# The last step of the experts: both streams' rows summed by a product with the matrix of equal rows

## The diff under test

In the last step alone, the two halves are no longer fetched, added and stored one after the other. One fetch gets the output rows of all 128 slots. A transpose on TensorE puts the slots' row numbers along the columns, and VectorE builds from it a 128x128 matrix `same`, which holds the slot's gate where two slots have the same row, and 0 elsewhere. The step's result is copied from PSUM to SBUF, half by ScalarE and half by VectorE, and multiplied by this matrix, so that every slot holds the sum over both halves. VectorE adds it to the fetched rows, and one store writes 128 rows; slots with the same row write the same numbers. The row numbers and gates of the last step are loaded once more in the form of 128 slots (`info_last`). Two semaphores are merged into one (`s_cz`).

```diff
+        info_last = route(2)
+        rows_f = route(1)
+        same = hh[:, 1, 0:P]
...
             sp.dma_start(slot_info[0:HP], info_dram.rearrange("(j h p) c -> p j h c", h=2, p=HP)).then_inc(s_infoin, 16)
+            sp.dma_start(info_last, info_dram[(NTM - 1) * P:NTM * P]).then_inc(s_infoin, 16)
...
-            for j in range(NTM):
+            for j in range(NTM - 1):
...
+            ids = bass.IndirectOffsetOnAxis(ap=info_last[:, 1:2].bitcast(I32), axis=0)
+            pool.wait_ge(s_accout, 16 * 2 * (NTM - 1))
+            pl.indirect_dma_start(accb[:, 0], None, out[:, :], ids, bounds_check=N - 1, oob_is_err=False).then_inc(s_accin, 16)
+            pool.wait_ge(s_yd, 4 * (NTM - 1) + 2)
+            pool.wait_ge(s_accin, 16 * (2 * NTM - 1))
+            pl.indirect_dma_start(out[:, :], ids, accb[:, 0], None, bounds_check=N - 1, oob_is_err=False).then_inc(s_accout, 16)
+            pool.wait_ge(s_accout, 16 * (2 * NTM - 1))
...
                 h_transposes(j, b, 0)
                 if not (isinstance(j, int) and j == NTM - 1):
                     x_transposes(j + 1, 1 - b)
+                else:
+                    pe.wait_ge(s_last, 1)
+                    tp.transpose(ps[6][:, 0:P], rows_f.to_broadcast([P, P]), ident).then_inc(s_slot_xT, 1)
                 h_transposes(j, b, 1)
...
             over_tiles(pe, tile)
+            pe.wait_ge(s_last, 4)
+            for o in range(2):
+                tp.matmul(ps[7 - o][:, 0:384], same, gs[:, 1, o * 384:(o + 1) * 384], start=True, stop=True).then_inc(s_last, 1)
...
                 if not last:
                     take_x(j + 1, 1 - b)
+                else:
+                    act.wait_ge(s_h, 2 * j)
+                    act.wait_ge(s_y, j + 2)
+                    sc.activation(gs[:, 1, 0:384], ps[4][:, 0:384], ACT.Copy).then_inc(s_last, 1)
...
+            def last_rows():
+
+                dve.wait_ge(s_slot_xT, 2 * NTM + 1)
+                dv.tensor_scalar(same, ps[6][:, 0:P], rows_f[:, 0:1], info_last[:, 0:1], ALU.is_equal, ALU.mult).then_inc(s_last, 1)
+                dve.wait_ge(s_h, 2 * NTM - 2)
+                dve.wait_ge(s_y, NTM + 1)
+                dv.tensor_copy(gs[:, 1, 384:768], ps[5][:, 0:384]).then_inc(s_last, 1)
+                dve.wait_ge(s_accin, 16 * (2 * NTM - 1))
+                for o in range(2):
+                    dve.wait_ge(s_last, 5 + o)
+                    cols = accb[:, 0, o * 384:(o + 1) * 384]
+                    dv.tensor_tensor(cols, cols, ps[7 - o][:, 0:384], ALU.add).then_inc(s_yd, 1)
...
-            for j in range(NTM):
+            for j in range(NTM - 1):
                 take_h(j)
                 take_hT(j)
                 if j == 0:
-                    dve.wait_ge(s_infoin, 16)
+                    dve.wait_ge(s_infoin, 32)
+                    dv.tensor_copy(rows_f, info_last[:, 1:2].bitcast(I32)).then_inc(s_last, 1)
+                    dve.wait_ge(s_last, 1)
                 add_rows(j, 0)
                 add_rows(j, 1)
+            take_h(NTM - 1)
+            take_hT(NTM - 1)
+            last_rows()
```

More of the change, by code:

```diff
@@ L404, in gps_layer @@
         s_tabin = sem("table_read")
-        s_cz = sem("counts_cleared")
-        s_diagc = sem("self_loops")
+        s_cz = sem("counts_cleared_and_self_loops")
         s_kps = sem("k_psum")
@@ L559, in gps_layer @@
         s_yd = sem("y_added")
+        s_last = sem("last_step")
         s_fout = sem("out_rows_written")
@@ L651, in ffn_sync @@
             sp.wait_ge(s_fout, 32 * NT)
-            sp.wait_ge(s_accout, 16 * 2 * NTM)
+            sp.wait_ge(s_accout, 16 * (2 * NTM - 1))
         def ffn_pool(pool):
@@ L678, in ffn_pool @@
             pool.wait_ge(s_fout, 32 * NT)
-            pool.wait_ge(s_infoin, 16)
-            for j in range(NTM):
+            pool.wait_ge(s_infoin, 32)
+            for j in range(NTM - 1):
                 for h in range(2):
@@ L690, in ffn_pool @@
                         .then_inc(s_accout, 16)
-            pool.wait_ge(s_accout, 16 * 2 * NTM)
+            ids = bass.IndirectOffsetOnAxis(ap=info_last[:, 1:2].bitcast(I32), axis=0)
[5 more added lines that the diff above has]
+            pool.wait_ge(s_accout, 16 * (2 * NTM - 1))
         def ffn_pe(pe, xf_turn):
@@ L1847, in _ @@
             act.wait_ge(s_acc, NCH)
-            act.wait_ge(s_diagc, NT)
+            act.wait_ge(s_cz, NT + 1)
             act.wait_ge(s_qps, KD * NG)
@@ L2134, in _ @@
             for t in range(NT):
-                dv.tensor_copy(counts[0:T, t, t * T:(t + 1) * T], ident[0:T, 0:T]).then_inc(s_diagc, 1)
-            dve.wait_ge(s_diagc, NT)
+                dv.tensor_copy(counts[0:T, t, t * T:(t + 1) * T], ident[0:T, 0:T]).then_inc(s_cz, 1)
+            dve.wait_ge(s_cz, NT + 1)
             counted = [0]
```

## The program it belongs to

```python
probs = softmax(x @ router_w)                  # 8 experts
gates, idx = top_k(probs, 2)                   # each row goes to two experts
gates = gates / sum(gates)
g = silu(x @ w_gate[e]); u = x @ w_up[e]       # for each expert e
expert_out = (g * u) @ w_down[e]
routed = sum over the row's two experts of gate * expert_out
x = x + alpha * shared + (1 - alpha) * routed
```

## The kernel as it stood

| what | value |
|---|---|
| time, median of 3 runs | 1648.29 us (1644.95 to 1649.01) |
| the profiled execution's own time | 1649.6 us |
| its span in the profile | 1647.9 us |
| busy in the span: TensorE, VectorE, GpSimd | 94%, 49%, 15% |
| chain that ended last, share of line 792 (the experts' products) | 30% |
| line 792: one product of 384 columns, mean of 3312 | 488 ns |
| line 1135: one add of 64x384, mean of 92 | 610 ns |
| line 685, last six fetches; line 689, last seven stores: median from issue to landing | 3.4 us; 2.9 us |

### Its profile

One profiled execution on the slowest core, in us unless ns is written; L12 is line 12 of the kernel. 1 busy time (PEld: TensorE's weight loads), 2 busy tenths in 40 slices (PEclk: granted clock), 3 DMA queues, 4 the chain that ended last, 5 costly groups with the idle time before them and its releaser, 6 DMA issues.

```text
span 1647.9 us, 21941 instructions
## 1 busy us (share of the span) xinstructions
PE 1554.3 (94%) x8496; PEld 1032.7 (63%) x8497; DVE 811.4 (49%) x1538; ACT 335.1 (20%) x492; POOL 252.5 (15%) x236
## 2 busy tenths in 40 slices
PE   6999999999899999999979999999999999999994
PEld 4466666557779999999977555444444444444441
DVE  6546447998876899984887333111111111111111
ACT  2321112001123245560372210100000100000000
POOL 1077830000000000000000027111111111111111
PEclk9999999999999999999989999999999999999997
DMA  9900020000004535223111327925628211614315
GB/s 251 353 1 2 2 61 1 1 1 1 1 1 111 159 84 170 57 42 71 44 46 59 144 48 162 341 75 176 221 79 290 95 48 48 215 43 159 96 31 186
DMA packets 85225, 163.79 MB, mean 99 GB/s; under 512 B 18762, under 2 KB 48704, under 8 KB 84889
## 3 DMA queue, kind: packets, MB, share of 16 engines
q1 hardware_dynamic: 66759, 119.07, 22.4%
q0 software_dynamic: 12128, 23.27, 6.2%
q10 hardware_dynamic: 6258, 20.40, 4.4%
HBM read 127.75 MB, written 37.56 MB: 100 GB/s over the span
## 4 chain that ended last, share of the span: by engine, by line
PE 69%; DVE 10%; POOL 7%; DMA 6%; issue 5%; ACT 1%; DVEq 1%; ACTq 0%; SPq 0%; POOLq 0%
PE bank L792 30%; POOL slot_table L1273 7%; PE bank L1592 6%; PE bank L1630 5%; PE bank L1494 5%; PE bank L1551 3%; PE bank L702 2%; PE bank L712 2%; PE bank L730 2%; DVE arena L2353 2%; PE bank L1430 2%; PE bank L1375 2%; DVE arena L2322 2%; PE bank L1678 1%; DMA out_dram<-arena 1%
## 5 line engine op out<-in xcount | busy, mean ns | idle before, releaser
L792 PE MATMUL bank<-arena 128*64 128x384 f32 x3312 | 541.5, 488 | 0.6 <-ACT arena L860 0.6
L792 PEld LDWEIGHTS bank<-arena 128*64 128x64 f32 x3312 | 237.6, 137 | 292.8 <-issue 291.9
L1135 DVE SCALAR_TENSOR_TENSOR arena<-bank,arena 64x384 f32<-64x384 f32 x92 | 52.6, 610 | 377.7 <-DMA arena<-out_dram,arena 223.0
L1630 PE MATMUL bank<-arena 125*125 125x198 f32 (+1 forms) x1200 | 191.7, 320 | 15.5 <-DVE arena L2322 15.4
L1630 PEld LDWEIGHTS bank<-arena 125*125 125x125 f32 x1200 | 184.9, 194 | 20.1 <-DVE arena L2322 19.8
L1592 PE MATMUL bank<-arena 128*125 128x192 f32 x960 | 162.2, 326 | 3.4 <-DVE arena L2275 2.5
L1592 PEld LDWEIGHTS bank<-arena 128*125 128x125 f32 x960 | 156.0, 188 | 4.3 <-DVE arena L2275 2.8
L1273 POOL DMA_INDIRECT slot_table<-arena x80 | 110.3, 1379 | 109.1 <-issue 109.1
L2159 DVE TENSOR_TENSOR arena<-arena,bank 125x417 f32 x186 | 109.3, 588 | 27.4 <-PE bank L1430 18.9
L2353 DVE SCALAR_TENSOR_TENSOR arena<-arena 125x1250 f32<-125x1250 f32 x60 | 90.8, 1514 | 10.2 <-ACT arena L1869 10.2
L659 POOL MEMSET arena<- 1x2500 f32 x1 | 2.2, 2176 | 598.1 <-DVE arena L2305 598.1
(11 more groups left out here) (296 smaller groups left out, 1566.4 us busy)
## 6 DMA issues: line engine op xcount, KB each, us to landing
arena<-in_L_ffn_w_gate_dram SPq DMA_DIRECT2D x9, 2304.0 KB, 9.2
arena<-in_L_ffn_w_up_dram SPq DMA_DIRECT2D x9, 2304.0 KB
arena<-in_L_ffn_w_down_dram SPq DMA_DIRECT2D x9, 2304.0 KB
arena<-score_rows ACTq DMA_DIRECT2D x18, 585.9 KB
expert_in<-arena SPq DMA_DIRECT2D x23, 384.0 KB, 10.1
arena<-expert_in ACTq DMA_DIRECT2D x23, 384.0 KB, 3.7
arena<-in_L_mix_w_qkv_dram SPq DMA_DIRECT2D x2, 2304.0 KB, 18.0
xn_columns<-arena SPq DMA_DIRECT2D x1, 3750.0 KB, 14.1
```

Source lines behind the costliest of these rows:

```text
L792: ins = tp.matmul(ps[bank][HP * h:HP * h + HP, 0:384], frm[:, b, k, HP * h:HP * h + HP], ew[h][i][:, k, n * 384:(n + 1) * 384], start=(k = ...
L1630: ins = tp.matmul(ps[bank][0:T, c * width:(c + 1) * width], ptile[0:T, j % NPT, dt * T:(dt + 1) * T], values(n - first, st), start=(st == ...
```

## A guess before measuring

The prediction took the serial add, store, fetch, add, store behind the last products to bound the end. A last store 9.5 us earlier, less 3.8 us, leaves 5.7 or a little more: from 1648.3 to 1642.0 us, range 1638.0 to 1645.5.

## Measured

The edit hardly moved the run time (-0.25%).

The changed kernel took 1647.30 us (median of 20 runs, 1643.23 to 1653.23); the kernel before, in 20 runs beside it, 1651.44 us (1644.95 to 1658.94). The ratio is 0.9975, with a 95% interval of 0.9965 to 0.9986: 4.1 us faster, 2.3 to 5.8 by the interval. The profiled execution took 1649.07 us, its span is 1647.0 us.

What follows compares the result with a forecast made beforehand.

Steps and rivals of the forecast that it cites:

- The level: Whole kernel: the time before the change, taken as 1648.3 us, from which the gain was subtracted to get 1642.
- The sum's gain: End of the program: 9.5 us from the earlier last store, less 3.8 us given back, leaves 5.7 us.
- The chain from the last product to the store: Last step: copy 0.56, product 0.49, two adds and handovers, some 2.4 us, then 0.8 us ahead of the issue.
- The one fetch early: Last step: the one fetch goes out where the first half's did, at 1616.73, some 7 us ahead of need.
- The transpose of the row numbers: Last step: transpose and comparison run beside the last products and cost next to nothing.
- What is given back: Only store, beside the last w_down load: it lands in 5.81 us instead of 2.04, so 3.8 us go back.
- The way to no gain: Only store: at twice 5.81 us under the load it lands near 1638.5, time about 1648; within 0.3% had 0.29.

## Review

### Why the direction was right and the time was not

The main cause is shown: the change takes the second round of fetch, add and store off the end of the program. With that round left out of the kernel before, and nothing else changed, the time from the last product to the end of the span (the tail) went from 24.3 to 17.3 us: the round is worth 7.0 us. The changed kernel's tail is 18.9 us, so the new last step costs 1.6 us of that, and 5.4 us are left. Each tail is of one profiled execution; by whole times, the kernel before without the second round is 4.8 us faster (2.0 to 7.4). The whole time of the changed kernel fell by 4.1 us (ratio 0.9975, interval 0.9965 to 0.9986), and the interval, 2.3 to 5.8 us, holds the 5.4. Some 0.3 us of what is missing lies outside the profile's span: in the kernels with the matrix the time exceeds the span by 2.01 to 2.09 us in every run, in all others whose span is on record by 1.67 to 1.78. What takes it is not known. Whether the rest of the change costs a microsecond elsewhere is below what these runs resolve, and was not tried alone.

- **The level (failed; this step put the time outside the range).** The prediction subtracted its gain from 1648.3 us, the median of three runs, and gave 1642.0 with a range up to 1645.5; 1647.30 was measured. Twenty runs of the kernel before, these three among them, have a median of 1651.44 us and lie between 1644.95 and 1658.94. So the level was 3.1 us low, and the range had no room for that: from 1651.4 us its upper end would have been 1648.6. Three runs did not fix it. The sum's gain of 5.7 us is near the tail's 5.4 and just inside the interval of the whole time; subtracted from 1651.4, it would have given 1645.7. The forecast of 1642.0 used 6.3 us, 0.6 more than the sum, for a store that lands as the load ends, which no row sized; 6.3 is outside the interval. Measured, the time fell by 0.25%, which is in the band within 0.3% that the prediction gave a chance of 0.29; it gave 0.66 to more.

  Six profiles show where part of the spread arises: the load of an expert's weights that waits for the rows' scatter went out between 1023.7 and 1032.0 us, some 600 us ahead of the tail, and with the latest issue TensorE waited for three loads at the start of the experts. This is not all of it: with the last load left out of the changed kernel it went out at 1027.0 us, as in the kernel before (1026.9), and the last product still ended 2.3 us later. No run tried this alone.
- **The chain from the last product to the store (mechanism right, one term too small).** It was put at 2.4 us of work plus 0.8 us ahead of the issue, 3.2 us; it measured 3.68. The product was priced at 0.49 us, the mean of one instruction. But there are two products, and each in f32 is two instructions in the trace: four took 1.57 us. The first add ran beside them, so that only one add was left behind. The store went out 9.0 us earlier behind the product instead of 9.5.
- **The one fetch early (right, with less room than said).** It was issued 7 us before the last product ended, as forecast, but took 6.9 us beside the load of `w_up`. In the changed kernel that was enough, as the adds began 1.7 us after the last product. With the product taken out the fetch, 7.0 us long, landed some 0.1 us after the last product, and the add waited for it.
- **The transpose of the row numbers (right).** It ran while TensorE waited for VectorE; the two groups of transposes around it began 0.80 us apart, before and after.
- **What is given back (size right, cause right in part).** The prediction took 3.8 us off the gain: the only store would run beside the last load of `w_down` and land in 5.81 us, as the first half's store did, instead of 2.04 us. The 2.04 us were those of the second fetch, but the old last store took about as little, 1.9, and the new store 5.7. Of these 3.8 us the load's doing is 2.8, as the store landed in 2.9 us without it. The other 1.0 us comes with the rows: the old last store moved less than 0.01 MB, as the last half of the slots was nearly empty, while now the rows of the first half, 0.12 MB, land last. With the load left out of the kernel before, a store of 0.12 MB landed in 2.80 us and the nearly empty one in 2.0. The load does not make the change worth less: it slowed the first store of the kernel before as much, 5.81 us against 2.80, and these 3.0 us are part of the 9.5 us by which the prediction had the last store go out earlier. With the load taken out of both kernels the gain in the tail is 5.2 us, with it 5.4. The Trainium skill tells of the mechanism: on its page "DMA: Bandwidth & Descriptors", under "Issuing engines are not separate DMA queues", transfers issued by different engines run on the same 16 DMA engines and interleave; the traces agree, with 5.7 against 2.9 us. The same page of the Trainium skill, under "Anatomy of one DMA — SWDGE (gpsimd) path", puts a fixed cost of about 2.0 us on each transfer issued by GpSimd; the 1.9 us of the nearly empty store agree.
- **The way to no gain (did not come).** The prediction feared that a store of 128 rows takes twice 5.81 us beside the load. It took 5.7, with no more rows to move than the first half's store before.

### What to carry to other kernels

A serial fetch, add and store costs its landing times even where it moves no data: drop whole rounds at the end of a program before making them faster, and price what replaces them by counting instructions (an f32 product is two here), not calls. Judge a change of a few microseconds at the end by the tail behind the last product, and take the level from many runs: here three runs were off by 3.1 us, more than half of the gain. A transfer that only has to be waited for may still slow the last store: the last load of weights, which no product reads, costs 2.9 us of the changed kernel's tail.

### What the runs showed of the hardware

GpSimd's DRAIN at the end of the program took 9.05 us in the four profiles without the second round of fetch, add and store, and 9.22 us in the two with it. It began some 0.2 us after GpSimd's last store had landed, and the program ended with it: in the kernel before without the second round, SyncE's last wait ended 1.3 us after the DRAIN had begun and did not move the end. Beside a load of 2304 KB, a store of 128 slots took 6.5 us where it was issued 2.1 us behind the last product, and 5.7 us where it was issued at 3.7 us; one of 64 slots took 5.8 us at 2.0. Each moved the same 0.12 MB, and each figure is of one profile. So of the 1.6 us by which the store of 128 slots was issued earlier, only 0.8 us were won while the DMA engines were busy.
